# Spreading two streams of filler matmuls over the steps of phase B in a one-layer language-model tower

### Which function is being tuned?

```python
h = tok(x)                                             # (16, 256, 256)
q, k, v = split(layernorm(h) @ Wattn + battn)          # 16 heads of 16
rel = tril(idx[:, None] - idx[None, :]); rk, rv = embk[rel], embv[rel]
att = einsum('bhtd,bhsd->bhts', q, k) * scale + einsum('bhtd,tsd->bhts', q, rk)
att = softmax(where(causal, att, -inf))
y = einsum('bhts,bhsd->bhtd', att, v) + einsum('bhts,tsd->bhtd', att, rv)
h = h + y @ Wproj + bproj
h = h + ffn(layernorm(h))
```

### What was edited?

Only tables of step numbers for phase B change; no instruction is added or removed. The relative values (16 matmuls a step, in eight steps) move from steps 3 to 10 to steps 3, 4, 6, 7, 9, 10, 12, 13, and their four copies from steps 5, 7, 9, 11 to steps 5, 8, 11, 14. The relative keys (8 matmuls a step, in sixteen steps) move from steps 6 to 21 to sixteen steps between 5 and 30 that hold no relative values. The tail of the phase before runs two steps later: its first step moves from step 20 to step 22.

```diff
-        Y2_AT = ({2 + k: (8 * k, 8 * k + 8) for k in range(4)}, {3 + k: (4 * k, 4 * k + 4) for k in range(8)})
-        Y2_COPY_AT = ((3, 4, 5, 6), (5, 7, 9, 11))
+        B_Y2_STEPS = (3, 4, 6, 7, 9, 10, 12, 13)
+        B_USE_STEPS = (5, 8, 11, 14, 15, 17, 18, 20, 21, 23, 24, 25, 26, 28, 29, 30)
+        Y2_AT = ({2 + k: (8 * k, 8 * k + 8) for k in range(4)}, {s: (4 * n, 4 * n + 4) for n, s in enumerate(B_Y2_STEPS)})
+        Y2_COPY_AT = ((3, 4, 5, 6), (5, 8, 11, 14))
...
-        A_AT = ({4 + n: range(*USE_ENDS[n:n + 2]) for n in range(len(USE_ENDS) - 1)}, {6 + n: range(n, n + 1) for n in range(16)})
-        BACK_AT = (((11, 1), (12, 0)), ((20, 1), (21, 1)))
-        YT_AT = (((13, 0), (13, 1)), ((23, 1), (24, 1)))
-        PROJ_AT = (((14, 1), (14, 1), (15, 1), (15, 1)), ((25, 1), (26, 1), (27, 1), (28, 1)))
+        A_AT = ({4 + n: range(*USE_ENDS[n:n + 2]) for n in range(len(USE_ENDS) - 1)}, {s: range(n, n + 1) for n, s in enumerate(B_USE_STEPS)})
+        BACK_AT = (((11, 1), (12, 0)), ((22, 1), (23, 1)))
+        YT_AT = (((13, 0), (13, 1)), ((25, 1), (26, 1)))
+        PROJ_AT = (((14, 1), (14, 1), (15, 1), (15, 1)), ((27, 1), (28, 1), (29, 1), (30, 1)))
```

### What does the profiler show before the change?

One profiled execution on the slowest core, in us unless ns is written; L12 is line 12 of the kernel. 1 busy time (PEld: TensorE's weight loads), 2 busy tenths in 40 slices (PEclk: granted clock), 3 DMA queues, 4 the chain that ended last, 5 costly groups with the idle time before them and its releaser, 6 DMA issues.

```text
span 1248.9 us, 30404 instructions
## 1 busy us (share of the span) xinstructions
PE 1154.9 (92%) x11456; PEld 1016.1 (81%) x11488; DVE 699.3 (56%) x1252; ACT 609.1 (49%) x1672; POOL 179.3 (14%) x208
## 2 busy tenths in 40 slices
PE   3889779999998999998999999979999999999998
PEld 2677668898997898987989887858887888878887
DVE  3899433456243564434553457646666576675664
ACT  2466554556353475444653555624444354354442
POOL 6763000011011111201111112111000000000000
PEclk9999765799976999988999789989999999999999
DMA  5577940442633346315354136520101101011000
GB/s 165 160 227 215 242 107 27 94 90 78 141 61 93 83 97 149 77 32 137 65 136 93 54 87 167 133 54 18 51 2 34 34 0 34 0 34 34 0 17 18
DMA packets 96378, 104.18 MB, mean 83 GB/s; under 512 B 9704, under 2 KB 88448, under 8 KB 95872
## 3 DMA queue, kind: packets, MB, share of 16 engines
q1 hardware_dynamic: 85616, 72.76, 21.1%
q0 software_dynamic: 10496, 29.58, 11.7%
q10 hardware_dynamic: 144, 0.13, 0.0%
HBM read 64.61 MB, written 37.75 MB: 82 GB/s over the span
## 4 chain that ended last, share of the span: by engine, by line
PE 75%; DVE 7%; issue 6%; ACT 5%; DMA 3%; SPq 2%; POOL 1%; DVEq 0%; ACTq 0%; POOLq 0%
PE ps L1388 13%; PE ps L1369 12%; PE ps L1182 11%; PE ps L1261 9%; PE ps L1202 7%; PE ps L1224 6%; PE ps L1241 4%; PE ps L1214 3%; PE ps L1297 3%; ACT probs L696 2%; PE ps L1379 2%; PE ps L1106 1%; DMA y_d<-y2s 1%; PE ps L1124 1%; SPq L446 1%
## 5 line engine op out<-in xcount | busy, mean ns | idle before, releaser
L696 ACT ACTIVATE probs<-ps,neg_max 128x128 f32<-128x128 f32 (+1 forms) x512 | 209.3, 425 | 42.6 <-DVE neg_max L923 31.4
L923 DVE TENSOR_REDUCE neg_max<-ps 128x2 f32<-128x512 f32 (+1 forms) x192 | 132.5, 690 | 154.6 <-PE ps L1214 152.1
L1182 PE MATMUL ps<-q_stack,r_stack 97*128 97x64 bf16 x1536 | 197.7, 288 | 10.9 <-DMA q_stack<-qk_d 6.8
L1182 PEld LDWEIGHTS ps<-q_stack,r_stack 97*128 97x128 bf16 x1536 | 166.2, 117 | 19.8 <-issue 12.2
L1388 PE MATMUL ps<-wo_hi,m_hi 128*128 128x256 f32 x512 | 153.8, 300 | 0.0
L1388 PE MATMUL ps<-wo_lo,m_hi 128*128 128x256 f32 x512 | 144.9, 283 | 0.0
L1388 PE MATMUL ps<-wo_hi,m_lo 128*128 128x256 f32 x512 | 144.8, 283 | 0.0
L793 ACT ACTIVATE acts<-ps,small 128x512 f32<-128x512 f32 x128 | 81.3, 684 | 126.3 <-DVE dec L1028 124.9
L1224 PE MATMUL ps<-ident,probs 128*128 128x128 f32 x768 | 127.8, 292 | 0.7 <-ACT probs L696 0.7
L801 ACT ACTIVATE m_hi<-masked 128x512 fp32r<-128x512 f32 x128 | 75.2, 626 | 104.8 <-PE ps L1388 98.2
L1035 DVE SCALAR_TENSOR_TENSOR masked<-ps,small,acts 128x512 f32<-128x512 f32 x128 | 90.1, 746 | 47.9 <-remote 26.6
(11 more groups left out here) (123 smaller groups left out, 1979.7 us busy)
## 6 DMA issues: line engine op xcount, KB each, us to landing
qk_d<-parts SPq DMA_DIRECT2D x32, 384.0 KB, 3.2
q_stack<-qk_d SPq DMA_DIRECT2D x48, 256.0 KB, 5.5
k_stack<-qk_d SPq DMA_DIRECT2D x192, 64.0 KB, 2.6
k_stack<-qk_d SPq DMA_DIRECT2D x48, 128.0 KB, 5.1
h_d<-h_new SPq DMA_DIRECT2D x8, 512.0 KB
v_d<-v_out SPq DMA_DIRECT2D x8, 512.0 KB, 5.0
v_in<-v_d SPq DMA_DIRECT2D x8, 512.0 KB, 7.0
y_d<-y1s POOLq DMA_DIRECT2D x32, 128.0 KB, 4.2
```

The lines of the kernel that those rows point to most:

```text
L696: ins = nc.scalar.activation(pr[:, cols], sc[:, cols], ACT.Exp, bias=neg_max[:, x:x + 1], accum_out=sums[par][:, x // XB, x % XB:x % XB + 1])
L923: nc.vector.tensor_reduce(neg_max[:, s * XP[par]:(s + 1) * XP[par]], ps[:, 2 + s % 2, :].rearrange("p (x s) -> p x s", x=XP[par]), AX.X, A ...
L1182: ins = nc.tensor.matmul(ps[:, a_bank(g, k), i * XS:(i + 1) * XS], r_stack[:, T - 1 - u:T - 1 - u + P], q_stack[par][:, :, t], start=True, ...
```

### How long did it take before?

| | |
|---|---|
| median of 3 runs | 1250.94 us (1243.98 to 1251.08) |
| profiled execution, its own time | 1250.43 us |
| its span | 1248.9 us |
| mean granted TensorE clock | 0.928 |
| TensorE matmul busy | 1154.9 us (92%) |
| VectorE, ScalarE, GpSimd busy | 699.3, 609.1, 179.3 us |
| second phase B, 412 to 436.5 us | TensorE busy 24.50 of 24.50 us, clock 1.00 |
| second phase B, 436.5 to 455 us | TensorE busy 18.50 of 18.50 us, clock 1.00 |
| second phase B, 455 to 463 us | TensorE busy 8.00 of 8.00 us, clock 1.00 |
| second phase B, 463 to 479.5 us | TensorE busy 16.02 of 16.50 us, clock 1.00 |

### What happened to the run time?

Slower: a run takes 0.88% more time than it did.

| | before | after |
|---|---|---|
| median of 18 runs | 1250.76 us (1238.07 to 1259.27) | 1260.14 us (1250.55 to 1266.79) |
| ratio | | 1.0088, 95% interval 1.0063 to 1.0113 |
| profiled execution, its own time | 1250.43 us | 1260.86 us |
| its span | 1248.9 us | 1259.3 us |
| its mean granted clock | 0.928 | 0.914 |

The account below looks back on a forecast made before the run. TensorE was taken to bound phase B. A gain of 2 to 3 us against a loss of 3 to 7 us led to 1252 us, range 1242 to 1261; chances: faster by over 1% 0.12, within 1% 0.76, slower 0.12.

Parts of the forecast that it names:

- the prediction's own sum: Whole kernel: a gain of 2 to 3 us against a loss of 3 to 7 us.
- The gain: Late in the three phases B with keys: moved keys cover idle TensorE time, at most 1 us each, 2 to 3 us.
- the fillers: Phase B: one step of relative keys adds 0.89 us, one of relative values 1.28 us, the values 1.87 us.
- The tail in the first three phases B: Last relative values to tail: 18.0 us against a path of 17.6 us; delays cost 0 to 1.5 us per phase.
- the slack: Second phase B before: GpSimd finished the sum 6.3 us before the tail used it; the change was to use this up.
- The last phase B: Without keys, 12.7 us against 17.6 stalls the tail 4.9 us, where before it was 1.9: about 3 us lost.
- The clock in phase A: Even load spares ScalarE's lag at phase A's start, keeps the clock up: could save some 15 us, giving 1236 us.

### Why was the prediction wrong?

The prediction was 1252 us, no change, in a range of 1242 to 1261; the measured 1260.14 us lies just inside the range's upper edge, and the kernel is slower by 0.88% (0.63% to 1.13%). The attention runs as four phases A and four phases B in turn; only steps of the phases B were moved.

**The main cause** is the move of the relative keys towards the end of the first three phases B, and by the estimate below most of its cost goes with a lower TensorE clock: with the keys alone moved the kernel took 1259.42 us (ratio 1.0103, 1.0067 to 1.0139), and the mean granted clock of the runs fell from 0.9274 to 0.9148. Across the runs of all the kernels, 0.01 of mean clock went with 5.1 us (a line fitted through them, each kernel with an offset of its own). By it, as an estimate, 6.5 of the 9.3 us by which the means differ go with the clock, and about 3 us are left at equal clock, near the 2.95 us by which its first three phases B were longer in the trace. For the whole change, whose runs had a mean of 1259.3 us against 1250.5 us of the kernel before in these later comparisons, the same line gives 3.5 us with the clock (0.9206 against 0.9274) and 5.3 us at equal clock, which is about the worst case of the prediction's own sum (a loss of 3 to 7 less a gain of 2 to 3).

**The gain: keys moved into idle time late in phase B were to win up to 1 us per phase, 2 to 3 us in all.** This step failed. There was less to win: TensorE's idle time in the last 16.5 us of the second phase B was 0.48 us before and 0.12 us after, so the prediction had put the gain at about twice the idle time it had read. The first and second phases B became 0.44 and 0.07 us shorter. The third became 1.12 us longer, since the tail now waited 1.09 us for GpSimd's sum in it. With the last phase B put back, the same three phases were 0.26, 0.93 and 1.26 us longer than before. With the keys alone moved, each of the three waited 0.99 us at its end for exponentials that ScalarE began only after evacuating late keys: the place that was to gain became a loss. Durations of 0.89, 1.28 and 1.87 us for the fillers, and that they simply add, were right: TensorE was full, and spreading its work over a full engine bought nothing.

**The tail in the first three phases B: the path of the relative values through DRAM takes 17.6 us, the slack is gone, and 0 to 1.5 us are lost in each.** Right: the waits were 0, 0 and 1.09 us in the profiled execution, and 0.57, 1.16 and 1.16 us with the last phase B put back.

**The last phase B: without keys its tail waits 4.9 us instead of 1.9, a loss of about 3 us.** The mechanism was right, and the wait was 4.86 us, against 1.36 before. That it came out within 0.1 us is partly luck: from the end of the last relative values to the end of the sum it took 18.6 us, not 17.6, and the steps in between took 13.8 us, not 12.7. The loss was under-sized: that phase grew by 4.6 us, 3.5 of them by the longer wait, and the clock was at its lower level (1.2 GHz) for some 6.9 us from within the standstill on. With only the last phase B changed, it grew by 4.7 us and the wait was 5.13 us; the whole kernel's ratio was 1.0034 (0.9997 to 1.0071), so this is the smaller part.

**The clock in phase A: an even load was to keep it up.** This was named as the way to faster, and the clock was left out of the sum otherwise: the phases A, whose tables the change does not touch, stand in it at no cost. That is the step that cost the forecast its direction. The second to fourth phases A grew by 10.1 us in the profiled executions, at a clock of 0.79, 0.77, 0.79 against 0.80, 0.93, 0.86. The first phase A, ahead of the change, was 5.3 us shorter in the same pair, so one pair of traces would not carry this. Two things do. The mean clock over the runs was 0.9148 with the keys alone moved and 0.9174 with the change but the last phase B put back, against 0.9274 before; with the last phase B alone changed it was 0.9273. And the second to fourth phases A together took 270.1 to 276.5 us in the four traces with late keys, against 266.4 and 259.6 us in the two whose first three phases B are as before (and 271.7 and 278.1 us in the two with early keys and repeated transposes).

**Why the clock fell stays open.** Two answers were tried: the denser end of phase B lowers it, or the moment does at which phase A reaches its thin part, the steps behind the relative values, where the relative keys are the main filler. Against the first, the kernel before with 0.77 us of repeated transposes in the middle of each of the first three phases B and nothing else took 1256.6 us (ratio 1.0058, 1.0019 to 1.0096), though only 2.1 us of work had been added, at a mean clock of 0.9223 against 0.9280. Also against it, the change with its last phase B put back had a clock of 0.9174, and with another 2.64 us of repeated transposes in each of those phases 0.9257. But the two differences in clock are 1.7 and 2.0 standard errors; over every run of both kernels the first shrinks to 0.9223 against 0.9253; and a shift of 1.76 us left the clock at 0.9253, so which shifts are bad was not found. Single traces do not settle it either. In the profiled executions the clock rose near the start of a phase B and fell first in the phase A behind it 126.3, 126.3 and 122.9 us later in the kernel before, and 122.9, 109.2 and 109.2 us later in the changed one; but with the last phase B put back, the same work up to there, it was 122.9, 122.9 and 109.2 us.

The Trainium skill, page "TensorE: Matmul & The Clock Gate", section "Part 1: The HAM clock gate", says that the gate follows TensorE's recent activity, in a window that runs freely and is not reset by a kernel. The first phase A agrees with it: the same work in both profiled executions took 72.28 us at a clock of 0.58 and 66.94 us at 0.74. The two shifts would fit as well, but are not clear of noise. The same section ties the lower level to an idle engine. Here the measurement differs: in the kernel shifted by 0.77 us the clock fell in the third phase A after TensorE had counted as busy for 13.73 of 13.73 us. This count uses modelled ends of matmuls, so what the gate itself saw is not shown.

### What carries over to other kernels?

Before spreading work evenly, look at the idle time of the engine that runs it in the stretch that is to receive it: 0.48 us of idle time in 16.6 us cannot return microseconds. When a producer is moved later by three steps and its consumer by two, count the slack of the path between them in the lightest stage that uses the same table: here the last phase B, without relative keys, went from a wait of 1.36 to one of 4.86 us. Where the granted clock moves within a kernel, a stage whose own steps are untouched can still change: moving the relative keys alone, with no instruction added, took the mean clock from 0.9274 to 0.9148. Compare mean clocks over many runs, and not one pair of traces, before a stage is believed untouched.

### What was not expected of the hardware?

The clock was mostly at its lower level in stretches that count as busy: 0.55 of full speed in the changed kernel, and 0.51 in the kernel before with 0.77 us of added work per phase, in 16 us of the third phase A in which TensorE was busy for 16.00 us. In the latter it had fallen after 13.7 us without an idle moment on record. And the same work can get different clocks from one execution to the next: the first phase A, ahead of every changed step, ran at 0.58 and took 72.28 us in one, and at 0.74 and 66.94 us in another.
